# Norms of a Mamba, attention and mixture-of-experts decoder layer: the reciprocal root as one power operation on GpSimd

## The diff under test

Both norms take their reciprocal root from one operation of GpSimd, `tensor_tensor` with the ALU's power, whose second operand is a small tile that holds -0.5. Ln and Exp on ScalarE and the three Newton operations on VectorE go. The variances plus epsilon, which lay in spare PSUM columns, now lie in SBUF. GpSimd takes the roots of norms 0 and 1 ahead of its first remainders, a group's root ahead of the next group's sum of squares, those of norms 2 and 3 after the last group's, and those of norms 4 and 5 in the last attention step. A wait of TensorE for the Newton step of a group becomes one for ScalarE's read of the variance.

```diff
@@ -652,7 +638,7 @@
 
                 pe.wait_ge(squares_done, g + 1)
                 if g >= 1:
-                    pe.wait_ge(newton, 3 * g)
+                    pe.wait_ge(mean_done, g)
                 else:
                     wait_read(pe, LAST_IN[VAR_BANK])
                 for b in range(NB):
...
@@ -898,15 +884,8 @@
                     wait_place(act, unit)
                     act.activation(hi(unit), raw(unit), ACT.Copy).then_inc(hi_done["act"], 1)
 
-            def root(m):
-
-                act.wait_ge(ln_dve, ln_steps(m, 3))
-                act.activation(ln_log[:, m:m + 1], ln_spare(m, 0), ACT.Ln).then_inc(ln_act, 1)
-                act.wait_ge(ln_act, 2 * m + 1)
-                act.activation(ln_r[:, m:m + 1], ln_log[:, m:m + 1], ACT.Exp, scale=-0.5).then_inc(ln_act, 1)
-
             def normed(m):
-                act.wait_ge(ln_dve, ln_steps(m, 7))
+                act.wait_ge(ln_shifted, m + 1)
                 if m >= NB:
                     act.wait_ge(ln_turned, m - NB + 1)
                 act.activation(xn[:, m % NB, :], x[:, m % NB, :], ACT.Identity, bias=ln_shift[:, m:m + 1],
...
@@ -945,8 +924,6 @@
             context_hi(1)
             for s in range(GAP_STEPS):
                 keys_hi(0, s)
-                if s < NB:
-                    root(s)
                 split_hi("start", 2 + s, 3 + s)
                 values_hi(0, s)
                 if s == 0:
...
@@ -1037,12 +1014,10 @@
 
             def roots(g):
                 act.wait_ge(var_done, g + 1)
-                act.activation(mean_sq, banks[VAR_BANK][0:T, g * NB:(g + 1) * NB], ACT.Identity, bias=eps[:],
+                if g >= 2:
+                    act.wait_ge(rstd_done, g - 1)
+                act.activation(mean_sq[:, g % 2, :], banks[VAR_BANK][0:T, g * NB:(g + 1) * NB], ACT.Identity, bias=eps[:],
                                scale=1.0 / GC).then_inc(mean_done, 1)
-                act.wait_ge(mean_done, g + 1)
-                act.activation(log_ms[:, g % 2, :], mean_sq, ACT.Ln).then_inc(log_done, 1)
-                act.wait_ge(log_done, g + 1)
-                act.activation(rstd0[:, g % 2, :], log_ms[:, g % 2, :], ACT.Exp, scale=-0.5).then_inc(rstd0_done, 1)
 
             for s in range(NG):
                 if s + 1 < NG:
...
@@ -1055,8 +1030,6 @@
             roots(NG - 1)
             keys_hi(1, 0)
             values_hi(1, 0)
-            root(NB)
-            root(NB + 1)
             split_hi(("scan", NG))
             keys_hi(1, 1)
             values_hi(1, 1)
...
@@ -1120,14 +1093,12 @@
                 if fill:
                     (keys_hi, values_hi)[s // 2](p + 1, 2 * (s % 2) + 1)
                 if n == NSLOT - 1:
-                    root(2 * NB)
                     normed(2 * NB)
                 if n < NSLOT - 1:
                     split_hi(("attn", n), 2 if n < TAIL else 0)
 
 
             norm_hi(2 * NB)
-            root(2 * NB + 1)
             norm_hi(2 * NB + 1)
             for n in range(NSLOT - 1, NSLOT + 1):
                 split_hi(("attn", n))
...
@@ -1173,7 +1144,13 @@
                     wait_hi(pool, unit)
                     pool.tensor_tensor(lo(unit), raw(unit), hi(unit).bitcast(F32), ALU.subtract).then_inc(lo_done["pool"], 1)
 
+            def ln_roots(m):
+                pool.wait_ge(half_made, 1)
+                pool.wait_ge(ln_moments, m + 1)
+                pool.tensor_tensor(ln_rstd[:, m:m + 1], ln_var[:, m:m + 1], minus_half[:, 0:1], ALU.pow).then_inc(ln_root, 1)
+
             pool.memset(zeros[:], 0.0).then_inc(zeros_made, 1)
+            pool.memset(minus_half[:], -0.5).then_inc(half_made, 1)
             pool.memset(eps[:], EPS).then_inc(const_pool, 1)
             pool.memset(ones[:], 1.0).then_inc(const_pool, 1)
             pool.dma_start(ident[:], d["ident"]).then_inc(ident_in, 16)
...
@@ -1184,6 +1161,8 @@
             pool.dma_start(tri[:], d["tri"]).then_inc(tok_in, 16)
             pool.dma_start(below[:], d["below"]).then_inc(tok_in, 16)
             pool.dma_start(mask_raw[:].rearrange("t (b s) -> t b s", b=NB), d["mask"].to_broadcast([T, NB, S])).then_inc(mask_in, 16)
+            for m in range(NB):
+                ln_roots(m)
             split_lo("start")
 
             made = [0]
...
@@ -1243,6 +1222,12 @@
                     pool.wait_ge(var_done, g)
                 pool.tensor_tensor(squares[:], square[:, 0, :], square[:, 1, :], ALU.add).then_inc(squares_done, 1)
 
+            def group_root(g):
+                pool.wait_ge(mean_done, g + 1)
+                if g >= 2:
+                    pool.wait_ge(group_added, NB * (g - 1))
+                pool.tensor_tensor(rstd[:, g % 2, :], mean_sq[:, g % 2, :], minus_half[:], ALU.pow).then_inc(rstd_done, 1)
+
             for b in range(NB):
                 make_steps(b)
             for b in range(NB):
...
@@ -1251,8 +1236,13 @@
                 if s + 2 < NG:
                     for b in range(NB):
                         make_steps(NB * (s + 2) + b)
+                if s >= 1:
+                    group_root(s - 1)
                 add_squares(s)
                 split_lo(("scan", s))
+            group_root(NG - 1)
+            for m in range(NB, 2 * NB):
+                ln_roots(m)
             split_lo(("scan", NG))
             pool.wait_ge(mask_in, 16)
 
...
@@ -1281,6 +1271,9 @@
                     norms(n + 2)
                 if n == 1:
                     split_lo(("attn", 0), 3)
+                if n == NSLOT - 1:
+                    for m in range(2 * NB, 3 * NB):
+                        ln_roots(m)
                 if not full:
                     split_lo(("attn", n), 0, 3 if n == 0 else None)
 
...
@@ -1319,19 +1312,17 @@
                 if meanwhile:
                     meanwhile()
                 ln_link(dve.bn_aggr(ln_mv[:, m, :], ln_stats[:, m, :]))
-                ln_link(dve.tensor_scalar(ln_spare(m, 0), ln_mv[:, m, 1:2], EPS, None, ALU.add))
+                dve.tensor_scalar(ln_var[:, m:m + 1], ln_mv[:, m, 1:2], EPS, None, ALU.add).then_inc(ln_moments, 1)
 
             def better(m):
 
                 a = slice(m, m + 1)
-                dve.wait_ge(ln_act, 2 * m + 2)
-                ln_link(dve.tensor_tensor(ln_spare(m, 1), ln_spare(m, 0), ln_r[:, a], ALU.mult))
-                ln_link(dve.scalar_tensor_tensor(ln_spare(m, 2), ln_spare(m, 1), -0.5, ln_r[:, a], ALU.mult, ALU.mult))
-                ln_link(dve.scalar_tensor_tensor(ln_rstd[:, a], ln_spare(m, 2), 1.5, ln_r[:, a], ALU.add, ALU.mult))
-                ln_link(dve.scalar_tensor_tensor(ln_shift[:, a], ln_mv[:, m, 0:1], -1.0, ln_rstd[:, a], ALU.mult, ALU.mult))
+                dve.wait_ge(ln_root, m + 1)
+                dve.scalar_tensor_tensor(ln_shift[:, a], ln_mv[:, m, 0:1], -1.0, ln_rstd[:, a], ALU.mult, ALU.mult).then_inc(ln_shifted, 1)
 
             def normed(m):
 
+                dve.wait_ge(ln_shifted, m + 1)
                 if m >= NB:
                     dve.wait_ge(ln_turned, m - NB + 1)
                 dve.tensor_scalar(xn[:, m % NB, :], x[:, m % NB, :], ln_rstd[:, m:m + 1], ln_shift[:, m:m + 1],
...
@@ -1476,13 +1467,7 @@
 
             def add_group(g):
                 v = g % 2
-                dve.wait_ge(rstd0_done, g + 1)
-                dve.tensor_tensor(part[:, 0, :], mean_sq, rstd0[:, v, :], ALU.mult).then_inc(newton, 1)
-                dve.wait_ge(newton, 3 * g + 1)
-                dve.scalar_tensor_tensor(part[:, 1, :], part[:, 0, :], -0.5, rstd0[:, v, :], ALU.mult, ALU.mult).then_inc(newton, 1)
-                dve.wait_ge(newton, 3 * g + 2)
-                dve.scalar_tensor_tensor(rstd[:, v, :], part[:, 1, :], 1.5, rstd0[:, v, :], ALU.add, ALU.mult).then_inc(newton, 1)
-                dve.wait_ge(newton, 3 * g + 3)
+                dve.wait_ge(rstd_done, g + 1)
                 for b in range(NB):
                     dve.wait_ge(r_done, NB * g + b + 1)
                     if g >= 1:
```

More of the change, by code:

```diff
@@ L212, in build @@
     ln_mv = sb("ln_mv", [T, 6, 2])
-    ln_log = sb("ln_log", [T, 6])
-    ln_r = sb("ln_r", [T, 6])
+    ln_var = sb("ln_var", [T, 6])
+    minus_half = sb("minus_half", [T, NB])
     ln_rstd = sb("ln_rstd", [T, 6])
@@ L262, in build @@
     ones = ms("ones", [P, 1])
-    log_ms = ms("log_ms", [T, 2, NB])
-    rstd0 = ms("rstd0", [T, 2, NB])
+    mean_sq = ms("mean_sq", [T, 2, NB])
     rstd = ms("rstd", [T, 2, NB])
@@ L312, in build @@
     acc = banks[0:2]
[L313 to L317, removed]
     x_in = [sem(f"x_in{b}") for b in range(NB)]
@@ L327, in build @@
     lo_done = {n: sem(f"lo_done_{n}") for n in ("pool", "dve")}
-    ln_dve, ln_act, ln_xn, ln_turned, ln_hi, ln_lo = (sem(n) for n in ("ln_dve", "ln_act", "ln_xn", "ln_turned", "ln_hi", "ln_lo"))
+    ln_dve, ln_moments, ln_root, ln_shifted, ln_xn, ln_turned, ln_hi, ln_lo = (
+        sem(n) for n in ("ln_dve", "ln_moments", "ln_root", "ln_shifted", "ln_xn", "ln_turned", "ln_hi", "ln_lo"))
     ln_xn_dve = sem("ln_xn_dve")
@@ L332, in build @@
```

(6 more changed lines are left out.)

## The computation

```python
def _layernorm(x, axis=-1, eps=1e-05):
    m = jnp.mean(x, axis=axis, keepdims=True)
    v = jnp.var(x, axis=axis, keepdims=True)
    return (x - m) / jnp.sqrt(v + eps)
...
# x: (16, 112, 512), fp32
x = x + _L0_attn_ref(_layernorm(x), ...)    # Mamba-2 mixer: projection, causal conv, scan
x = x + _L0_xattn_ref(_layernorm(x), ...)   # cross-attention over 375 context rows, 16 heads on 8 key-value heads
x = x + _L0_ffn_ref(_layernorm(x), ...)     # 8 experts, top 2, and a shared expert
...
# inside the mixer, 8 groups of 256 columns
yg = y.reshape(Bb, Ll, G, D_SSM // G)
var = jnp.mean(yg * yg, axis=-1, keepdims=True)
y = (yg * lax.rsqrt(var + EPS)).reshape(Bb, Ll, D_SSM) * norm_w
return y @ W_out + b_out
```

## Where the time went without the edit

| | |
|---|---|
| time, median of 3 runs (lowest to highest) | 410.49 us (409.79 to 427.51) |
| span of the profiled execution, slowest core | 408.2 us |
| spans of the 8 cores | 403.3 to 408.2 us |
| TensorE busy with matmuls | 387.6 us, 95% of the span |
| VectorE busy | 277.0 us, 68% |
| ScalarE busy | 235.0 us, 58% |
| GpSimd busy | 125.7 us, 31% |
| chain that ended last, by engine | TensorE 84%, ScalarE 5%, VectorE 4%, DMA 4%, GpSimd 1% |
| granted TensorE clock, median of each die | 0.989 and 0.983 |

### Its profile

How to read it: one execution, slowest core, us unless ns; L and a number is a source line. 1 busy time by engine, 2 the same in 40 slices (tenths; PEclk the granted TensorE clock), 3 DMA queues, 4 the chain that set the end, 5 groups by cost and what they waited for, 6 DMA issues and landing times.

```text
span 408.2 us, 7782 instructions; the slowest of 8 cores (403.3 to 408.2 us)
## 1 busy us (share of the span) xinstructions
PE 387.6 (95%) x2740; PEld 340.1 (83%) x2740; DVE 277.0 (68%) x674; ACT 235.0 (58%) x561; POOL 125.7 (31%) x142
## 2 busy tenths in 40 slices
PE   6599699998999989999999999999999999999996
PEld 5589699994555469899999999799999999999994
DVE  2475999976877685664545547757986777776752
ACT  3357778685453754766667668355564646464630
POOL 4157520202443654487366577120000000000000
PEclk9989899999999999999999999999999999999999
DMA  7933356520121374143132223122765656556301
GB/s 188 289 109 141 123 187 216 162 89 1 59 98 49 114 259 152 47 133 99 27 134 78 79 79 108 49 80 79 235 225 176 213 183 207 180 207 202 110 0 45
DMA packets 11205, 53.19 MB, mean 130 GB/s; under 512 B 1552, under 2 KB 2112, under 8 KB 11168
## 3 DMA queue, kind: packets, MB, share of 16 engines
q1 hardware_dynamic: 10288, 51.28, 38.2%
q0 software_dynamic: 336, 0.65, 0.9%
q10 hardware_dynamic: 544, 0.77, 0.7%
HBM read 52.24 MB, written 0.46 MB: 129 GB/s over the span
## 4 chain that ended last, share of the span: by engine, by line
PE 84%; ACT 5%; DVE 4%; DMA 4%; POOL 1%; issue 1%; SPq 1%; ACTq 0%; DVEq 0%
PE bank L186 23%; PE bank L187 22%; PE bank L188 22%; PE bank L673 7%; DMA w_raw<-in_w_dram 4%; PE bank L758 2%; PE bank L621 2%; PE bank L647 1%; DVE conv L1394 1%; PE bank L695 1%; PE bank L659 1%; ACT w_hi L899 1%; PE bank L527 1%; POOL w_lo L1174 1%; PE bank L633 1%
## 5 line engine op out<-in xcount | busy, mean ns | idle before, releaser
L186 PE MATMUL bank<-xt,w_hi 128*128 128x224 f32 x476 | 132.9, 279 | 4.2 <-DVE conv L1394 3.7
L187 PE MATMUL bank<-xt,w_hi 128*128 128x224 f32 x476 | 131.6, 276 | 0.0
L188 PE MATMUL bank<-xt,w_lo 128*128 128x224 f32 x476 | 131.0, 275 | 0.0
L899 ACT ACTIVATE w_hi<-w_raw 128x512 fp32r<-128x512 f32 x176 | 102.1, 623 | 8.5 <-DMA w_raw<-in_w_dram 6.0
L186 PEld LDWEIGHTS bank<-xt,w_hi 128*128 128x128 f32 x476 | 91.9, 193 | 8.3 <-issue 5.4
L187 PEld LDWEIGHTS bank<-xt,w_hi 128*128 128x128 f32 x476 | 92.0, 193 | 1.7 <-issue 0.2
L188 PEld LDWEIGHTS bank<-xt,w_lo 128*128 128x128 f32 x476 | 92.1, 193 | 0.0
L1174 POOL TENSOR_TENSOR w_lo<-w_raw,w_hi 128x512 fp32r<-128x512 f32 x57 | 72.5, 1289 | 61.5 <-ACT w_hi L899 61.5
L1303 DVE TENSOR_TENSOR w_lo<-w_raw,w_hi 128x512 fp32r<-128x512 f32 x119 | 77.8, 708 | 6.8 <-ACT w_hi L899 6.8
L1143 ACT ACTIVATE silu<-bank 128x224 f32<-128x224 f32 x33 | 11.8, 357 | 53.0 <-PE bank L188 53.0
L1675 DVE TENSOR_TENSOR scaled<-silu,scale 128x224 f32<-128x224 f32 (+3 forms) x41 | 15.9, 388 | 27.7 <-ACT silu L1143 27.6
(11 more groups left out here) (195 smaller groups left out, 749.7 us busy)
## 6 DMA issues: line engine op xcount, KB each, us to landing
w_raw<-in_w_dram SPq DMA_DIRECT2D x63, 768.0 KB, 4.3
w_raw<-in_w_dram SPq DMA_DIRECT2D x3, 256.0 KB, 6.8
c_raw<-in_ctx_t_dram ACTq DMA_DIRECT2D x2, 376.0 KB, 8.1
x<-in_x_dram SPq DMA_DIRECT2D x2, 224.0 KB, 12.5
out_dram<-x SPq DMA_DIRECT2D x2, 224.0 KB, 2.5
b_out<-in_b_out_dram POOLq DMA_DIRECT2D x1, 224.0 KB, 8.9
par<-in_par_dram POOLq DMA_DIRECT2D x1, 148.0 KB, 7.8
mask_raw<-in_mask_dram POOLq DMA_DIRECT2D x1, 82.0 KB, 12.6
```

The source lines that it names most:

```text
L186: pe.matmul(out, w_hi, x_hi, start=start, stop=False)
L187: pe.matmul(out, w_hi, x_lo, start=False, stop=False)
L188: return pe.matmul(out, w_lo, x_hi, start=False, stop=stop)
L899: act.activation(hi(unit), raw(unit), ACT.Copy).then_inc(hi_done["act"], 1)
```

## A guess before measuring

TensorE, 95% busy, was taken to bound the kernel. Gains of 0.4 + 0.1 (after the last attention block), 0.5 (between mixer and attention) and 0.1 (start) sum to 1.1 us, from about 410.3 to 409.2 us, range 407.6 to 412.0.

## Measured

New time over old: 1.011, so slower.

The changed kernel took 415.69 us (median of 4 runs, 414.68 to 416.74), the kernel before 411.06 us in the same comparison. The ratio is 1.011, with a 95% interval of 1.009 to 1.0129: slower by about 4.6 us, where 1.1 us faster had been forecast.

What follows compares the result with a forecast made beforehand.

Steps and rivals of the forecast that it cites:

- The step that failed: Between mixer and attention: without two pairs of Ln and Exp on ScalarE, TensorE's 1.42 us wait for normed rows shrinks by 0.5 us.
- The mixer was called neutral: In the mixer: adds waited for TensorE's products, 6.7 us in all, more than for roots; TensorE paces it, nothing gained.
- 0.4 forecast: After the last attention block, norm 5: the power runs beside norm 4's remainder, saving 0.4 us of TensorE's 0.44 us wait.
- 0.1 forecast: After the last attention block, norm 4: it may give another 0.1 us.
- The power with its hops: All norms: one GpSimd power on one or two columns, hops between engines included, estimated at 0.5 us; no row priced it.
- Norm 5's normed rows: After the last attention block: with only the shift left on VectorE, these rows come some 0.55 us earlier.
- The 0.1 us counted for the start: In the kernel's start: waits end on loads of weights, so only 0.1 us of gain was counted.
- The rival named in the prediction: Three layer norm stages: an element-by-element power of 3 us enters each wait, kernel near 416 us; slower by over 2%: chance 0.04.

## Review

### Why the prediction was wrong

The forecast was 409.2 us, 1.1 us less than before; the kernel took 415.69 us, 4.6 us more than the 411.06 us of before in the same comparison.

- **The main cause.** Between mixer and attention VectorE computes norm 2's shift (minus the mean times the root, one column) from two operands in SBUF. In the changed kernel it began 0.29 us before GpSimd started three weight remainders (a weight minus its rounded part) in a row, and it was held until the last of them ended: 4.04 us in place of 0.16 us, on all eight cores. ScalarE's normed rows waited for it, and TensorE for those. With the mean in PSUM, so that the shift had one operand in SBUF, it took 0.15 us in the same place, and the kernel 1.002 times the time before. With the remainders put behind the shifts by one wait, or with one root moved ahead of three remainders, the stretch from the mixer's last product to the first query took about 10.05 us on nearly all cores, where the change took 14.4 to 16.8 us and the kernel before 10.64 us.
- **By the Trainium skill.** The Trainium skill, page "SBUF — State Buffer", section "Who interferes with whom", states that a VectorE instruction with two SBUF inputs contends with a GpSimd instruction that reads SBUF, and one with at most one such input outside the 2-port modes does not. The traces agree: 4.04 us with two, 0.15 us with one. The Trainium skill also states, on the same page in the section "SBUF: two separate sides", that the shared pair is held for one whole instruction by the one that starts first. Most holds here end with one instruction (1.15 and 1.21 us beside remainders of 1.3 us). The one of 4.04 us does not: the shift started while a root was running and ahead of all three remainders, and it ended behind the third. Here the measurement decides.
- **The step that failed** was the one on this stretch: taking two pairs of Ln and Exp from ScalarE would shorten TensorE's wait of 1.42 us by 0.5 us. It counted what leaves ScalarE and not what that sets free: ScalarE's splits came 0.59 us sooner, GpSimd's remainders were then ready at once, and they met VectorE's shift. The wait grew to 3.45 us on all eight cores. The gain itself was rightly seen: with one root moved ahead of three remainders the wait was 0.83 us and the stretch 0.59 us shorter than before (10.64 to 10.05 us).
- **A place that was passed over.** The mixer was called neutral, as its adds wait for products. For its duration that nearly held (47.20 to 47.38 us). But the last group's root was put behind three remainders of 3.7 us, and the adds waited 4.43 us for it on the slowest core. By itself that cost next to nothing (with the remainders put behind the shifts the stretch took 10.05 to 10.07 us on seven cores and 10.31 us on one, late adds and all); with the faster ScalarE it set the meeting up. With only the group norms taken back to Ln, Exp and Newton step the kernel was back at 0.9996 of the time before, with only the layer norms taken back at 1.0061.
- **The clock.** The wait was only part of the price. After it TensorE's granted clock was 0.55 to 0.73 on the eight cores, where it was 1.00 before, and the products from the first normed rows to the first query took 5.58 us in the median in place of 4.02 us, with no idle time between them. So some 1.6 us of the 4.0 us that the stretch lost lie in the lower clock, and the rest in waits. Every core with the long hold lost clock, one core of the kernel with a multiplication in the power's place included (0.69 after 3.07 us idle); all others that can be compared stayed at 1.00 in this part. The slowest core fared worst: it had waited another 1.05 us just before, for a key's remainder, and its clock was 0.55 for 7 us, near the lower of TensorE's two levels (a 128x256 product took 0.41 us there against 0.28 us). Its stretch took 16.76 us, where five others took 14.4 to 14.7 us.
- **What held.** After the last attention block the power ran beside the remainder of the norm before; the stretch fell from 13.16 to 12.53 us, 0.63 us where 0.5 us was forecast: norm 5 gave 0.48 us of it (0.4 forecast) and norm 4 0.16 us (0.1 forecast), on the slowest cores.
- **What was mis-sized.** The power with its hops was put at 0.5 us. It took 0.55 us on one column and 0.70 us on two by itself, and 0.74 us from the end of the variance (268.42) to the start of the shift (269.16), hops included. Norm 5's normed rows were to come 0.55 us sooner; they came 0.30 us sooner behind the remainder of norm 4, and 0.48 us sooner behind its transposes. The 0.1 us counted for the start cannot be read from the runs, as the first variance product varies by more than that from core to core.
- **The rival named in the prediction** (a power of 3 us, and a kernel near 416 us) did not happen; that its time lies near the measured one is chance. Price was no more than a side cause. A multiplication of 0.19 us in the power's place made the mixer's stretch 0.18 us shorter and the one around norms 4 and 5 0.29 us, about 0.5 us together; it left the kernel at 1.0039, with the long hold on one core and one of about 1.2 us on seven. That the order alone mattered is shown by the kernel with all fourteen powers and one moved, at 0.9994 (0.9955 to 1.0033).

With the hold gone, gains of 0.59 and 0.63 us are seen in the stretches, and a loss of 0.17 us in the mixer, but the ratio's interval is too wide to confirm the forecast gain of 1.1 us as time.

The kernel before already showed the hold: in its start the same one-column shift, for norm 1, took 1.26 to 1.29 us on four cores beside one remainder, and 0.16 us on the others. Norm 2's shift had ended 0.08 us ahead of its remainders.

**Still open:** why this shift was held over three remainders, and not until the end of the instruction under way. In the kernel with the multiplication one core of eight had 3.65 us and seven about 1.2 us, with the shift 0.09 us behind the first remainder's start on all but one of them. When ScalarE's rounded parts were ready does not sort the cases either: on one core with the short hold all three were ready 0.22 us or more before the shift, on the core with the long one only two.

### What to carry to other kernels

When small operations go from one engine to another, list what the relieved engine now does sooner and what that releases, and look at every VectorE operation with two SBUF operands, or with all its tensors in SBUF, that may then fall beside GpSimd work: even one column can be held for as long as a whole run of GpSimd operations. In the trace of before, look for small operations of that kind with an odd duration: a hold may be there already. Such an operation on a critical chain is protected by one operand in PSUM, or by a wait that puts GpSimd's run behind it. An engine's order is fixed by its instruction stream (the last group's root stood 3.7 us behind remainders that were ready): put a small result that others wait for ahead of bulk work that is ready.

### What the runs showed of the hardware

- GpSimd's power took 0.55 us on 112x1 and 0.70 us on 112x2; a multiplication of the same forms took 0.19 us for both. The first of a kernel took longer on most cores: 1.12 to 1.22 us for the power on seven of eight, 0.74 to 0.98 us for the multiplication.
- A one-column VectorE operation with both inputs in SBUF that started while GpSimd's power was running took 0.15 us where no remainder followed at once, and 4.04 us where three followed back to back.
- A held operation comes out at the end of a GpSimd operation (1.15 to 1.25 us beside remainders of 1.3 us), but not always of the first: 3.65 and 4.04 us were seen up to the end of the third remainder, and 3.50 us for normed rows of 112x512, up to 0.29 us behind it.
- After TensorE had stood idle for 3.07 or 3.45 us its granted clock was 0.55 to 0.73 for the next 5.3 to 6.8 us, on nine cores of nine; where the idle time before the same products was 0.83 or 1.42 us it was 1.00.
